# GpSimd waits for one batch's gathered rows before it gathers the next batch's, in layer 1 of a two-layer graph network

## The chip, the cores and the metric

One core of one Trainium2 chip. The metric is the time of one execution on the device in microseconds; lower is better.

## What is computed

The node table `x` has 100,000 rows of 256 floats, and there are 25,000 edges. Layer 0 adds normalised, weighted messages along the edges to the table; layer 1 sends each edge's two end rows through a small network and adds the mean per target node.

```python
deg = jnp.maximum(jax.ops.segment_sum(jnp.ones(dst.shape, jnp.float32), dst, num_segments=100000), 1.0)
deg_isqrt = deg ** (-0.5)
h = jnp.maximum(_layernorm(x), 0.0)
# layer 0: gather rows dst, scatter-add into rows src
x = x + deg_isqrt[:, None] * segment_sum((deg_isqrt[:, None] * h)[dst] * edge_weight[:, None], src)
# layer 1: gather both ends of every edge, scatter-add into rows dst
h = jnp.maximum(_layernorm(x), 0.0)
x_i, x_j = h[dst], h[src]
feat = jnp.concatenate([x_i, x_j - x_i], axis=-1)      # 25000 x 512
msg = jax.nn.relu(feat @ W1 + b1) @ W2 + b2            # 512 -> 512 -> 256
x = x + segment_sum(msg, dst) / (segment_sum(ones, dst) + 1e-08)
```

## The kernel before

The edges are cut into 50 batches (`NB`) of 4 tiles (`W`) of 125 edges. Layer 0 ends near 1000 us of the span; the rest is layer 1. There GpSimd issues 8 indirect gathers per batch (2 ends x 4 tiles). The first two batches' rows land in `ends`, from where VectorE takes them; the rows of the others land in one of two `stage_rows` buffers, SyncE stores them to `ends_d` in DRAM, and ScalarE's queue loads them back when their turn comes. All 50 batches are gathered before anything is scattered, since the scatters add into the same table. TensorE meanwhile runs the network batch after batch, and the sums per target row go to `sums_d` in DRAM. Once the last gathered rows are stored, SyncE loads the sums back into `stage_rows`, now used as four buffers (`BACK`), and GpSimd scatters them, 4 indirect DMAs per batch, and waits for each batch's to land before the next.

Of the kernel before, what the change touches and what calls it, by code (L numbers as in the profile page):

```python
# [5 lines left out]
def gnn_preln_two_layers(nc, x, src, dst, edge_weight, w1, b1, w2, b2, out):  # L6
# [28 lines left out]
    W = 4  # L35
# [22 lines left out]
    PREP_ROUNDS = 16  # L58
    RING0 = 26
    BACK = 4  # L60
    LEAD0 = 24
    DW = 4

# [13 lines left out]
    with ctx:  # L77
# [3 lines left out]
        def sem(name):  # L81
            return ctx.enter_context(nc.semaphore(name))
# [33 lines left out]
        with ExitStack() as stage:  # L116
# [65 lines left out]
            @block.sync  # L182
            def _(sp):

                sp.wait_ge(padded, 3)
                sp.dma_start(keys[0:EP, 0, :], src.rearrange("(p t) -> p t", t=T)).then_inc(edges_in, 16)
                sp.dma_start(keys[0:EP, 1, :], dst.rearrange("(p t) -> p t", t=T)).then_inc(edges_in, 16)
                sp.dma_start(weight[0:EP, :], edge_weight.rearrange("(p t) -> p t", t=T)).then_inc(edges_in, 16)
                sp.dma_start(w1_f[:], w1.rearrange("(k p) h -> p k h", p=P)).then_inc(weights_in, 16)
                sp.dma_start(w2_f[:], w2.rearrange("(k p) d -> p k d", p=P)).then_inc(weights_in, 16)  # L190
                sp.dma_start(b1_f[:], b1.rearrange("(k p) -> k p", p=P)).then_inc(weights_in, 16)
                for a in range(G):
                    sp.dma_start(b2_rows[:, a, :], b2.partition_broadcast(P)).then_inc(weights_in, 16)
                sp.wait_ge(zeroed, 1)
                sp.dma_start(spare_rows, zero_rows[:]).then_inc(rows_out, 16)
                for k in range(FLIGHT):
                    sp.dma_start(out_head[k], x_flat[k]).then_inc(bulk[k], 16)

                with sp.Fori(1, PREP_ROUNDS) as r:
                    for k in range(FLIGHT):  # L200
                        sp.wait_ge(bulk[k], 16 * r)
                        sp.dma_start(out_head[bass.ds(FLIGHT * r + k, 1)],
                                     x_flat[bass.ds(FLIGHT * r + k, 1)]).then_inc(bulk[k], 16)
# [154 lines left out]
        with ExitStack() as stage:  # L358
# [84 lines left out]
            def _(pool):  # L443
# [6 lines left out]
                def gather(b, j):  # L450
                    if j == 0 and b >= 2:

                        pool.wait_ge(normed_done, b + 1)
                    pool.indirect_dma_start(  # L454
                        out=rows[b % 2][:, j, :], out_offset=None, in_=x,
                        in_offset=bass.IndirectOffsetOnAxis(ap=row_idx[:, W * b + j:W * b + j + 1], axis=0))\
                        .then_inc(rows_in[b % 2], 16)
# [11 lines left out]
                def scatter_end(b):  # L469

                    pool.wait_ge(scattered, 16 * W * (b + 1))
                    pool.sem_inc(ring_free, 1)

                for b in range(LEAD0):
                    for j in range(W):
# [5 lines left out]

                left = W * (NB - LEAD0)
                for b in range(NB):
                    scatter(b)
                    for n in range(min(left, 5 * b // 2), min(left, 5 * (b + 1) // 2)):
                        gather(LEAD0 + n // W, n % W)
                    scatter_end(b)
# [317 lines left out]
        with ExitStack() as stage:  # L805
# [43 lines left out]
            ends_first = [sem(f"ends_first{q}") for q in range(2)]  # L849
            ends_in = [sem(f"ends_in{q}") for q in range(2)]  # L850
            staged = [[sem(f"staged{q}{end}") for end in range(2)] for q in range(2)]
# [30 lines left out]
            kept = [sem(f"kept{q}") for q in range(2)]  # L882
            back_in = [sem(f"back_in{k}") for k in range(BACK)]
            back_free = sem("back_free")
# [5 lines left out]
            def back(b):  # L890

                k = b % BACK
                return stage_rows[k // 2][:, k % 2 * W:(k % 2 + 1) * W, :]
# [9 lines left out]
            def _(sp):  # L903
# [14 lines left out]
                for b in range(NB):  # L918
                    sp.wait_ge(kept[b % 2], 16 * (b // 2 + 1))
                    if b >= BACK:  # L920
                        sp.wait_ge(back_free, b - BACK + 1)
                    sp.dma_start(back(b).rearrange("p j d -> p (j d)"), sums_d[b, :, :]).then_inc(back_in[b % BACK], 16)

            @block.gpsimd
            def _(pool):
                def gather(b, n):
                    end, j = n // W, n % W
                    if b >= 4 and j == 0:

                        pool.wait_ge(spilled[b % 2][end], 16 * (b // 2 - 1))  # L930
                    at = W * b + j
                    pool.indirect_dma_start(  # L932
                        out=(ends if b < 2 else stage_rows)[b % 2][:, n, :], out_offset=None, in_=out,
                        in_offset=bass.IndirectOffsetOnAxis(ap=keys[:, 1 - end, at:at + 1], axis=0))\
                        .then_inc(ends_first[b] if b < 2 else staged[b % 2][end], 16)

                def scatter(b, g):

                    if g == 0:
                        pool.wait_ge(back_in[b % BACK], 16 * (b // BACK + 1))  # L940
                        pool.wait_ge(e_target_ready, b + 1)
                    for j in range(G * g, G * g + G):
                        pool.indirect_dma_start(  # L943
                            out=out, out_offset=bass.IndirectOffsetOnAxis(ap=e_targets_all[:, b, j:j + 1], axis=0),
                            in_=back(b)[:, j, :], in_offset=None, compute_op=ALU.add)\
                            .then_inc(e_scattered, 16)

                def scatter_end(b, g):

                    if (g + 1) * G % DW == 0:  # L950
                        pool.wait_ge(e_scattered, 16 * G * (GROUPS * b + g + 1))
                    if g == GROUPS - 1:
                        pool.sem_inc(back_free, 1)

                for b in range(NB):
                    for n in range(2 * W):
                        gather(b, n)


                for q in range(2):  # L960
                    pool.wait_ge(ends_first[q], 16 * 2 * W)
                    for end in range(2):
                        pool.wait_ge(spilled[q][end], 16 * (HALF - 1))

                for b in range(NB):
                    for g in range(GROUPS):
                        scatter(b, g)
                        scatter_end(b, g)
# [375 lines left out]
```

## Time and profile before

| | before |
|---|---|
| time, median of 3 runs | 2219.08 us (2213.23 to 2220.51) |
| profiled execution | 2220.72 us, span 2218.9 us |
| TensorE busy | 1801.6 us (81%) |
| VectorE busy | 1569.3 us (71%) |
| ScalarE busy | 1028.6 us (46%) |
| GpSimd busy | 1276.3 us (58%) |
| L932, gathers of layer 1 into `stage_rows`, x384 | 385.1 us busy, mean 1003 ns |
| L943, scatters of layer 1, x200 | 321.9 us busy, mean 1609 ns, 363.9 us idle before them |
| TensorE busy, 1200 to 1300 us | 97.13 us |
| TensorE busy, 1900 to 2000 us | 99.43 us |

Busy times are sums over the whole span. An indirect DMA's time on GpSimd is the time of its issue; the rows land later.

### The profile page before, as it was taken

How to read it: one execution, taken by the hardware profiler on the slowest of the kernel's cores; microseconds unless marked ns; L12 is line 12 of the kernel's file. 1: busy time of each engine (PE TensorE's matmuls, PEld its weight loads, DVE VectorE, ACT ScalarE, POOL GpSimd, SP SyncE). 2: the span in 40 equal slices, each digit the busy share in tenths (PEclk: the TensorE clock that was granted, in tenths of full speed). 3: DMA queues.
4: the chain of work that ended last, by engine and by line, in shares of the span. 5: the costliest groups of instructions: out<-in, count | busy, mean ns of one | idle time of the engine just before them, and what ended most of it. 6: DMA issues, size and time to landing. Idle time of an engine off the chain costs nothing.

```text
span 2218.9 us, 47355 instructions
## 1 busy us (share of the span) xinstructions
PE 1801.6 (81%) x14820; PEld 1597.0 (72%) x14820; DVE 1569.3 (71%) x6006; ACT 1028.6 (46%) x2106; POOL 1276.3 (58%) x1024
## 2 busy tenths in 40 slices
PE   7958877875667656504899999999999999999995
PEld 2258877875667556503788888888888888989894
DVE  8969988986668666504677777777777777777772
ACT  0024444443334333303556565565655656566562
POOL 2033323478888878756777777775555555543233
PEclk9978999998888778856999999999999999999998
DMA  8999999555566656544888898888877777775554
GB/s 294 313 301 335 328 326 329 148 105 99 103 105 111 102 100 103 72 52 140 279 279 285 271 285 279 277 286 251 179 159 175 167 162 187 151 168 112 129 113 85
DMA packets 172043, 429.60 MB, mean 194 GB/s; under 512 B 30077, under 2 KB 95624, under 8 KB 165512
## 3 DMA queue, kind: packets, MB, share of 16 engines
q0 software_dynamic: 86400, 131.14, 32.8%
q1 hardware_dynamic: 35676, 181.94, 23.4%
q10 hardware_dynamic: 49936, 116.19, 16.7%
q8 instruction: 9, 0.15, 0.0%
q14 instruction: 22, 0.18, 0.0%
HBM read 299.05 MB, written 232.50 MB: 240 GB/s over the span
## 4 chain that ended last, share of the span: by engine, by line
PE 33%; DVE 8%; issue 5%; ACTq 3%; ACT 3%; POOL 1%; DMA 1%; DVEq 0%; POOLq 0%
PE ps_h L1269 18%; PE ps_s L1298 8%; PE ps_m L1283 5%; DVE e_moments L991 3%; PE ps_t L1256 2%; DVE out_sum L1063 2%; ACTq L1136 2%; ACT feat_hi L1159 2%; DVE feat_lo L1058 1%; ACT hid L1166 1%; DVE out_lo L1068 1%; ACTq L1128 1%; POOL ends L932 1%; ACTq L1178 1%; POOL table_out L943 0%
## 5 line engine op out<-in xcount | busy, mean ns | idle before, releaser
L943 POOL DMA_INDIRECT table_out<-stage_rows,e_targets_all x200 | 321.9, 1609 | 363.9 <-DMA stage_rows<-sums_d 140.8
L932 POOL DMA_INDIRECT stage_rows<-table_out,keys x384 | 385.1, 1003 | 117.0 <-issue 117.0
L464 POOL DMA_INDIRECT table_out<-sums_ring,targets_all x200 | 332.1, 1661 | 90.6 <-issue 61.9
L771 PE MATMUL ps_deg<-table,hot 128*128 128x128 bf16 x5600 | 330.4, 222 | 33.1 <-DVE hot L516 33.1
L771 PEld LDWEIGHTS ps_deg<-table,hot 128*128 128x128 bf16 x5600 | 321.9, 100 | 37.1 <-issue 23.5
L454 POOL DMA_INDIRECT rows<-in_x,row_idx x200 | 207.5, 1038 | 244.5 <-ACT normed L698 189.8
L1269 PE MATMUL ps_h<-feat_hi,w_hi 128*128 128x512 f32 x800 | 322.7, 403 | 24.7 <-ACT hid L1166 24.6
L785 PE MATMUL ps_sum<-msg_hi,same 128*128 128x260 f32 x800 | 158.0, 328 | 221.3 <-issue 214.0
L1269 PE MATMUL ps_h<-feat_lo,w_hi 128*128 128x512 f32 x800 | 317.7, 397 | 0.0
L1269 PE MATMUL ps_h<-feat_hi,w_lo 128*128 128x512 f32 x800 | 317.7, 397 | 0.0
L785 PEld LDWEIGHTS ps_sum<-msg_hi,same 128*128 128x128 f32 x800 | 134.3, 231 | 228.6 <-issue 228.5
L1283 PE MATMUL ps_m<-w_hi,hid_hi 128*128 128x256 f32 x800 | 232.0, 290 | 1.3 <-DVE hid_lo L1053 1.3
L1058 DVE TENSOR_TENSOR feat_lo<-ps_t,feat_hi 128x512 fp32r<-128x512 f32 x200 | 128.9, 686 | 143.6 <-ACT feat_hi L1159 143.6
L1283 PE MATMUL ps_m<-w_lo,hid_hi 128*128 128x256 f32 x800 | 223.3, 279 | 0.0
L1283 PE MATMUL ps_m<-w_hi,hid_lo 128*128 128x256 f32 x800 | 223.2, 279 | 0.0
L1152 ACT ACTIVATE ends<-ends,e_shift,e_rstd 128x256 f32<-128x256 f32 x400 | 211.1, 588 | 0.5 <-DVE e_shift L1006 0.5
L1269 PEld LDWEIGHTS ps_h<-feat_hi,w_hi 128*128 128x128 f32 x800 | 151.1, 189 | 78.4 <-ACT hid L1166 44.2
L1256 PE MATMUL ps_t<-ident,ends 128*128 128x128 f32 x800 | 105.5, 276 | 90.2 <-ACT ends L1152 86.3
L1269 PEld LDWEIGHTS ps_h<-feat_hi,w_lo 128*128 128x128 f32 x800 | 151.1, 189 | 36.5
L516 DVE TENSOR_SCALAR hot<-hi_row,hi_ident 128x1024 bf16<-128x1024 f16 x350 | 147.5, 492 | 41.9 <-DMA hi_row<-hi_rows 34.1
L1173 ACT ACTIVATE out_hi<-out_sum 128x512 fp32r<-128x512 f32 x100 | 63.2, 632 | 241.3 <-DVE out_sum L1063 241.3
L1269 PEld LDWEIGHTS ps_h<-feat_lo,w_hi 128*128 128x128 f32 x800 | 151.2, 189 | 30.2
(141 smaller groups left out, 3793.7 us busy)
## 6 DMA issues: line engine op xcount, KB each, us to landing
table_out<-in_x SPq DMA_DIRECT2D x400, 250.0 KB, 6.9
ends_d<-stage_rows SPq DMA_DIRECT2D x96, 512.0 KB, 3.8
ends<-ends_d ACTq DMA_DIRECT2D x96, 512.0 KB
sums_d<-e_sums ACTq DMA_DIRECT2D x50, 512.0 KB, 3.9
stage_rows<-sums_d SPq DMA_DIRECT2D x50, 512.0 KB, 4.0
hi_row<-hi_rows ACTq DMA_DIRECT2D x50, 256.0 KB
src_row<-src_rows ACTq DMA_DIRECT2D x50, 256.0 KB
dst_row<-dst_rows ACTq DMA_DIRECT2D x50, 256.0 KB, 5.6
```

The costliest lines, as they stand in the source:

```text
L454: pool.indirect_dma_start(out=rows[b % 2][:, j, :], out_offset=None, in_=x, in_offset=bass.IndirectOffsetOnAxis(ap=row_idx[:, W * b + j:W ...
L464: pool.indirect_dma_start(out=out, out_offset=bass.IndirectOffsetOnAxis(ap=targets_all[:, b, j:j + 1], axis=0), in_=sums_ring[:, b % RING0 ...
L771: last = nc.tensor.matmul(ps_deg[q][k][:, j * P:(j + 1) * P], hot[:, c, k, j * P:(j + 1) * P], table[:, c, part, :], start=(c == 0 and par ...
L785: nc.tensor.matmul(ps_sum[a][:, 0:CW], same[:, j, a * P:(a + 1) * P], msg_hi[:, j, :], start=(j == 0), stop=False)
L932: pool.indirect_dma_start(out=(ends if b < 2 else stage_rows)[b % 2][:, n, :], out_offset=None, in_=out, in_offset=bass.IndirectOffsetOnAx ...
L943: pool.indirect_dma_start(out=out, out_offset=bass.IndirectOffsetOnAxis(ap=e_targets_all[:, b, j:j + 1], axis=0), in_=back(b)[:, j, :], in ...
L1058: nc.vector.tensor_tensor(feat_lo[:, k, :], ps_t[k % 2][:], feat_hi[:, k, :].bitcast(fp32), ALU.subtract).then_inc(feat_lo_done, 1)
L1152: last = nc.scalar.activation(ends[q][:, r, :], ends[q][:, r, :], ACT.Relu, bias=e_shift[q][:, r:r + 1], scale=e_rstd[q][:, r:r + 1])
L1256: last = nc.tensor.transpose(ps_t[k % 2][:, j * P:(j + 1) * P], ends[q][:, end * W + j, c * P:(c + 1) * P], ident[:])
L1269: last = nc.tensor.matmul(ps_h[m % 2][:], w[:, k, m * P:(m + 1) * P], f[:, k, :], start=(k == 0 and n == 0), stop=(k == KF - 1 and n == 2))
L1283: last = nc.tensor.matmul(ps_m[g][:, a * D:(a + 1) * D], h[:, m, at:at + P], w[:, m, :], start=(m == 0 and n == 0), stop=(m == KH - 1 and ...
L1298: last = nc.tensor.matmul(ps_s[g][:, a % G * D:(a % G + 1) * D], peers[q][:, j, (a - w) * P:(a - w + 1) * P], part[:, j, :], start=(n == 0 ...
```

## The change

Ahead of every batch's gathers but the first's, GpSimd waits until all eight gathers of the batch before have landed. `BURST` is 1, so it does so at each of the 49 boundaries.

```diff
     BACK = 4
+    BURST = 1
     LEAD0 = 24
...
+                def gathers_landed(b):
+
+                    for end in range(2):
+                        if b < 2:
+                            pool.wait_ge(ends_first[b], 16 * 2 * W)
+                        else:
+                            pool.wait_ge(staged[b % 2][end], 16 * W * (b // 2))
+
+
                 for b in range(NB):
+                    if b > 0 and b % BURST == 0:
+                        gathers_landed(b - 1)
                     for n in range(2 * W):
                         gather(b, n)
```

## Rows read from the trace of the kernel before

**Rows 1.** One line of the kernel, L932: nanoseconds of an issue, first and last start.

```profile
L932 POOL DMA_INDIRECT stage_rows<-table_out,keys x384: 942/947/1732, 1024.4 to 1525.0; - x192
...
DMA to landing us min/median/max: 2.7/2.8/3.9
```

**Rows 2.** Timeline of GpSimd, batches 0, 1, 38, 39: start, length, instruction, idle before.

```profile
1539.67 1.86 POOL L943 DMA_INDIRECT table_out<-stage_rows,e_targets_all  x1 [13.49 <-DVE e_targets_all L1049]
...
1550.23 1.55 POOL L943 DMA_INDIRECT table_out<-stage_rows,e_targets_all  x1 [3.08 <-DMA table_out<-stage_rows,e_targets_all]
...
1979.30 1.55 POOL L943 DMA_INDIRECT table_out<-stage_rows,e_targets_all  x1 [5.23 <-DMA table_out<-stage_rows,e_targets_all]
1997.73 1.76 POOL L943 DMA_INDIRECT table_out<-stage_rows,e_targets_all  x1 [11.28 <-DMA stage_rows<-sums_d]
```

**Rows 3.** Timeline of GpSimd, the first scatters of batches 48 and 49.

```profile
2194.59 1.55 POOL L943 DMA_INDIRECT table_out<-stage_rows,e_targets_all  x1 [13.00 <-DMA stage_rows<-sums_d]
...
2204.83 1.55 POOL L943 DMA_INDIRECT table_out<-stage_rows,e_targets_all  x1 [3.09 <-DMA table_out<-stage_rows,e_targets_all]
```

## The prediction

> In layer 1's phase TensorE paces the kernel at about 22.6 us per batch, and is busy in nearly all of it. GpSimd works ahead of it with all 50 batches' gathers and only then scatters. It gathers a batch in about 10.2 us and issues the last gather at 1525.0, when TensorE is near batch 20, so the gathers themselves have much room [rows 1].
>
> The change adds a wait at 49 batch boundaries. Today the next gather starts 1.25 us after the last one of the batch. A gather lands 2.8 us after its issue [rows 1], and GpSimd needs roughly 0.7 us more from a landing to its next start: the scatter at 1550.23 shows the same kind of wait, 3.08 us idle [rows 2]. That is 3.5 us in place of 1.25, so 2.3 us a batch and about 113 us over the phase. No work is removed. At the start batch 1's rows come about 2.3 us later, which VectorE waits for before batch 0's features; I count 2 us of that on the path.
>
> The question is whether the scatters can absorb 113 us. Their backlog ran from 1539.67 to batch 38 at 1979.30, or 11.57 us a batch; from 1997.73 on each waits for its sums instead [rows 2]. The last two start at 2194.59 and 2204.83 [rows 3]. Moved by 113 us, the first starts near 1653, and batch 49 would start at 1653 + 49 x 11.57 = 2220. TensorE delivers the last sums for a start near 2197, so the backlog lasts to the very end. The final batches see fewer competing loads and go at 10.3 us each [rows 3], which takes 5 us back: 2215. Against 2204.83 that is 10 us, or 15 without the relief. The wait may cost somewhat more under contention, so I take 13 us.
>
> The strongest way to no slowdown: if landing waits cost only 1.9 us and the scatters keep 10.9 us a batch, the backlog ends in time and the kernel takes 2220 us.
>
> I predict 2232 us, 2220 to 2246 holding it 8 times in 10. Chances: faster 0.05, same 0.25, slower 0.70.

## The result and the profile after

The changed kernel takes 2309.5 us (median; 2298.38 to 2315.34) against 2218.86 us (2212.01 to 2222.92) for the kernel before, run beside it: a ratio of 1.0406, 95% interval 1.0386 to 1.0426. It is slower by 90.6 us; 13 us were forecast, and the range ended at 2246. The direction was right, the size was not.

The page of the profile, parts 1 and 2 and two rows of part 5 (the change moves L932 to L933 and L943 to L944):

```profile
span 2304.9 us, 47404 instructions
PE 1802.4 (78%) x14820; PEld 1597.8 (69%) x14820; DVE 1569.6 (68%) x6006; ACT 1028.2 (45%) x2106; POOL 1278.5 (55%) x1024
...
PE   7968777855765666118999999999999999999900
...
POOL 2032222588888888555555555555545555545565
...
L933 POOL DMA_INDIRECT stage_rows<-table_out,keys x384 | 386.9, 1008 | 307.4 <-issue 302.1
L944 POOL DMA_INDIRECT table_out<-stage_rows,e_targets_all x200 | 321.5, 1607 | 256.6 <-DMA table_out<-stage_rows,e_targets_all 153.4
```

Every engine is busy for as long as before, and TensorE ends when it did: its last sums start at 2191.2 us, against 2192.9 before (first the row of the trace before, then that of the trace after).

```profile
L1298 PE MATMUL ps_s<-out_hi,peers x800: 274/283/357, 1075.2 to 2192.9; 128*128 128x256 f32 x160
...
L1310 PE MATMUL ps_s<-out_hi,peers x800: 273/283/357, 1074.5 to 2191.2; 128*128 128x256 f32 x160
```

But TensorE's two last slices of the page are empty. The gathers' idle time went from 117.0 us to 307.4 us, and that of the scatters fell from 363.9 to 256.6 us. Time that GpSimd spent waiting for TensorE's sums near the end is now spent waiting among the gathers.

The timeline of GpSimd after shows the same turning points as [rows 2] and [rows 3] do for before: the last gather, the first scatters of batches 0 and 1, and those of batches 48 and 49.

```profile
1718.85 1.04 POOL L933 DMA_INDIRECT stage_rows<-table_out,keys  x1 [0.30 <-issue]
1729.91 1.62 POOL L944 DMA_INDIRECT table_out<-stage_rows,e_targets_all  x1 [10.01 <-DMA stage_rows<-sums_d]
...
1744.03 1.56 POOL L944 DMA_INDIRECT table_out<-stage_rows,e_targets_all  x1 [6.88 <-DVE e_targets_all L1061]
...
2280.64 1.55 POOL L944 DMA_INDIRECT table_out<-stage_rows,e_targets_all  x1 [3.17 <-DMA table_out<-stage_rows,e_targets_all]
...
2290.78 1.55 POOL L944 DMA_INDIRECT table_out<-stage_rows,e_targets_all  x1 [2.98 <-DMA table_out<-stage_rows,e_targets_all]
```

The gathers' starts run from 1003.6 to 1718.9 us, 715 us in place of 521 (1004.2 to 1525.0). The scatters start 190.2 us later (1729.91 against 1539.67) and need 560.9 us for 49 steps, 11.45 us a batch. No later batch waits for `stage_rows<-sums_d` any more: the backlog lasts to the end. Batch 49 starts 86.0 us later (2290.78 against 2204.83), and the span is 86.0 us longer.

### The profile page after: what moved, and what is told of

Its sections match the earlier page's. It is cut to its first block and busy times, and to the rows that moved or that the text cites. A ratio compares the mean times of both kernels' runs of the same rounds, so it can differ in the third digit from the quotient of the medians.

```text
span 2304.9 us, 47404 instructions
## 1 busy us (share of the span) xinstructions
PE 1802.4 (78%) x14820; PEld 1597.8 (69%) x14820; DVE 1569.6 (68%) x6006; ACT 1028.2 (45%) x2106; POOL 1278.5 (55%) x1024
## 5 line engine op out<-in xcount | busy, mean ns | idle before, releaser
L933 POOL DMA_INDIRECT stage_rows<-table_out,keys x384 | 386.9, 1008 | 307.4 <-issue 302.1
L944 POOL DMA_INDIRECT table_out<-stage_rows,e_targets_all x200 | 321.5, 1607 | 256.6 <-DMA table_out<-stage_rows,e_targets_all 153.4
L1065 DVE TENSOR_TENSOR hid_lo<-hid,hid_hi 128x512 fp32r<-128x512 f32 x200 | 137.7, 689 | 49.0 <-ACT hid_hi L1181 49.0
```

Source lines behind the costliest of these rows:

```text
L933: pool.indirect_dma_start(out=(ends if b < 2 else stage_rows)[b % 2][:, n, :], out_offset=None, in_=out, in_offset=bass.IndirectOffsetOnAx ...
L944: pool.indirect_dma_start(out=out, out_offset=bass.IndirectOffsetOnAxis(ap=e_targets_all[:, b, j:j + 1], axis=0), in_=back(b)[:, j, :], in ...
L1065: nc.vector.tensor_tensor(hid_lo[:, m, :], hid[m % 2][:], hid_hi[:, m, :].bitcast(fp32), ALU.subtract).then_inc(hid_lo_done, 1)
```

## Why a wait is longer than its cheapest case: the traces

The first two waits, and one in TensorE's steady stretch; start, length, instruction, idle before:

```profile
1015.94 0.94 POOL L933 DMA_INDIRECT ends<-table_out,keys  x1 [2.57 <-DMA ends<-table_out,keys]
...
1028.14 0.94 POOL L933 DMA_INDIRECT stage_rows<-table_out,keys  x1 [2.50 <-DMA ends<-table_out,keys]
...
1341.22 0.36 ACTq L1190 DMA_DIRECT2D sums_d<-e_sums  x1
1341.44 0.95 POOL L933 DMA_INDIRECT stage_rows<-table_out,keys  x1 [0.30 <-issue]
1341.82 0.34 ACTq L1140 DMA_DIRECT2D dst_row<-dst_rows  x1
1342.83 0.88 ACTq L1148 DMA_DIRECT2D ends<-ends_d  x2
1348.95 1.33 POOL L933 DMA_INDIRECT stage_rows<-table_out,keys  x1 [6.57 <-issue]
```

The first two cost 2.2 us more than the usual 0.30 us between gathers, which is what was forecast. The one at 1348.95 costs 6.3 us more. Here ScalarE's queue had just sent off all that it moves once a step: 512 KB of sums, the target keys to every partition (256 KB) and 1 MB of rows for TensorE. The same trace in two stretches; after the engines' busy times come the granted clock, the DMA engines' busy share and GB/s:

```profile
1341.00:1349.00 8.00, 7.80 (x34) 6.01 (x33) 5.13 (x21) 5.75 (x12) 1.13 (x3) 1.00 0.89 272
1351.00:1357.00 6.00, 6.00 (x53) 6.00 (x52) 3.90 (x13) 3.79 (x8) 4.78 (x5) 1.00 0.38 107
```

In the wait at 1348.95 the DMA engines are busy 0.89 of the time, in the stretch after it 0.38. "<-issue" hides what ended the wait, but SyncE's queue, which waits for the same rows to store them, shows it. First a boundary without a burst, then SyncE's store at the boundary of the burst (two stores of one line stand as x2):

```profile
1302.65 1.00 POOL L933 DMA_INDIRECT stage_rows<-table_out,keys  x1 [0.30 <-issue]
1304.21 1.94 SPq L910 DMA_DIRECT2D ends_d<-stage_rows  x2
1306.42 0.96 POOL L933 DMA_INDIRECT stage_rows<-table_out,keys  x1 [2.77 <-issue]
...
1348.36 8.49 SPq L910 DMA_DIRECT2D ends_d<-stage_rows  x2
```

At the boundary of the burst SyncE sent its store at 1348.36, 6.9 us after the last gather's issue and 0.6 us before GpSimd's next. So the last rows' landing ended the wait, not a staging buffer that came free.

Over 49 boundaries the idle time sums to 202.7 us, 4.14 us each; 13 of them are over 5 us. The long waits are those that meet the burst. At 12 boundaries ScalarE's load of the keys starts between 3.8 us before and 0.7 us after the start of the last gather; these 12 waits are 6.3 to 7.9 us, 7.11 us on average. At the other 37 it starts at least 5.9 us before or 1.4 us after; those waits are 2.5 to 5.3 us, 3.17 us on average.

## Experiments

**Theory A:** a boundary costs the landing of the last gathers, which shares the DMA engines with what other queues move; the scatters' backlog takes in about 100 us of it, and the rest reaches the end. Rivals: the stores and staging buffers set the waits (B), each wait costs the kernel its share (C), the wait instructions or the bound on gathers in flight cost in themselves (D). The phase below is from the first gather's start to the last's; it, the waits and the first scatter are from one trace of each kernel, and the times of the three kernels that cut the stores or the keys and sums are of one run each.

| kernel | phase | waits over 5 us | first scatter | time |
|---|---|---|---|---|
| before | 520.7 us | none | 1539.67 | 2218.86 us |
| changed | 715.3 us | 13 | 1729.91 | 2309.5 us |
| waits one batch behind | 522.9 us | none | 1550.79 | 2220.99 us |
| waits at every second batch | 618.0 us | 4 | 1639.84 | 2228.12 us |
| stores to `ends_d` a quarter | 705.8 us | 13 | 1725.5 | 2309.11 us |
| keys and sums a quarter | 701.3 us | 9 | 1718.5 | 2274.27 us |
| loads of `ends` a quarter | 688.4 us | 10 | 1706.7 | 2265.42 us |
| loads, keys and sums a quarter | 661.8 us | 1 | 1674.4 | 2225.0 us |

The kernel before, run beside these, took 2222.23 us (19 runs), and 2213.72 us (one run) beside the two that cut the keys and sums. The ratios below go by these.

### Wait for the batch before last

```diff
-                    if b > 0 and b % BURST == 0:
-                        gathers_landed(b - 1)
+                    if b > 1 and b % BURST == 0:
+                        gathers_landed(b - 2)
```

> The changed kernel, but ahead of batch b GpSimd waits for the rows of batch b-2 in place of b-1, with the same number of wait instructions (one boundary less). Theory A (what costs is the time in which GpSimd sits idle until the last rows have landed): these rows have landed some 10 us earlier, GpSimd does not stop, the gather phase stays near 521 us and the time is that of before, 2219 us within 0.3%. Rival D (the instructions of the waits, or the bound on how many gathers are in flight, cost in themselves): the phase is longer by tens of us, and the time over 2226 us.

Measured: 2220.99 us, 0.9996 of before (0.9984 to 1.0009). The phase is 522.9 us, and two gathers on either side of a boundary start 1.25 us apart as ever:

```profile
1275.25 0.95 POOL L933 DMA_INDIRECT stage_rows<-table_out,keys  x1 [0.30 <-issue]
1276.50 0.95 POOL L933 DMA_INDIRECT stage_rows<-table_out,keys  x1 [0.30 <-DMA stage_rows<-table_out,keys]
```

The wait instructions are free when the rows have landed, and D falls as far as they go. Its other half, the bound on gathers in flight, is not tested by this: in all these kernels, the one before too, from the fifth batch on the gathers into a staging buffer wait until the rows of the batch before last, which lay in it, are stored. The added waits ask for what was certain already.

### Wait at every second boundary

```diff
-    BURST = 1
+    BURST = 2
```

> The changed kernel with BURST 2: GpSimd waits at 24 boundaries in place of 49. Theory A (the scatters' backlog can take in about 100 us of delay, and only what is beyond it reaches the end): 24 waits of 3.9 us net are 94 us, the scatters start near 1635, and the last batch's would start at 1635 + 49 x 11.5 = 2199 against 2205 before, so the end hardly moves: 2217 to 2227 us. Rival C (each wait costs the kernel its share, by delaying the rows that TensorE needs or by stretching everything alike): half of the 90 us, about 2264 us.

Measured: 2228.12 us, 1.0022 of before (1.0007 to 1.0036), 1 us over the range of A and far below C's 2264. The phase grew by 97.3 us, 4.05 us for each of 24 waits. The first scatter and that of batch 49:

```profile
1639.84 1.62 POOL L944 DMA_INDIRECT table_out<-stage_rows,e_targets_all  x1 [11.13 <-DMA stage_rows<-sums_d]
...
2212.99 1.55 POOL L944 DMA_INDIRECT table_out<-stage_rows,e_targets_all  x1 [3.16 <-DMA table_out<-stage_rows,e_targets_all]
```

The scatters took 573.2 / 49 = 11.70 us each, a little more than A's 11.5, so that the backlog just reached the end. 100 us of delay at the first scatter moved batch 49's by 8 us, and 5.4 us of both are only a later start of the phase in this trace (first gather at 1009.68 us, against 1004.25); the 190 us of the change moved it by 86. The slack is near 100 us, and beyond it the delay counts almost in full. C falls.

### Short loads of `ends`

```diff
-                        act.dma_start(ends[q][:, end * W:(end + 1) * W, :].rearrange("p j d -> p (j d)"),
-                                      ends_d[bass.ds(b, 1), :, end * W * D:(end + 1) * W * D]
+                        act.dma_start(ends[q][:, end * W:end * W + 1, :].rearrange("p j d -> p (j d)"),
+                                      ends_d[bass.ds(b, 1), :, end * W * D:(end * W + 1) * D]
```

> The changed kernel, but ScalarE's queue loads only the first of the four tiles of each end back from ends_d (128 KB a load in place of 512 KB); the other three tiles keep older rows, so this part of the result is left out. Theory A (the wait at a boundary is long because the last gathers share the DMA engines with the 1 MB that is loaded for TensorE once a step): the 13 or so long waits of about 7 us go, the 49 waits fall from 4.2 us to near 2.7 us, the gather phase takes about 640 us in place of 715, the scatters start near 1655, and they go nearer to 10.3 us a batch, so that TensorE sets the end again: 2220 to 2230 us. Rival B (the length of the wait comes from something else at the boundary, such as the store of the staged rows or the free staging buffer): the waits keep their lengths, the scatters start near 1730, and the kernel takes 2250 us or more.

Measured: 2265.42 us, 1.0183 of before (1.016 to 1.0206); the phase is 688.4 us, 27 us shorter, not 75. A as stated missed: the long waits shrank to between 5.3 and 5.9 us but did not go, and the time is over 2250 us, as B had it, though the waits did not keep their lengths. The loads are one part of it.

### Short stores to `ends_d`

```diff
-                                         stage_rows[q][:, end * W:(end + 1) * W, :].rearrange("p j d -> p (j d)"))\
+                                         stage_rows[q][:, end * W:end * W + 1, :].rearrange("p j d -> p (j d)"))\
...
-                                      ends_d[bass.ds(b, 1), :, end * W * D:(end + 1) * W * D]
-                                      .rearrange("o p w -> (o p) w")).then_inc(ends_in[q], 16)
+                                      x[end * W * P:(end + 1) * W * P, :].rearrange("(p j) d -> p (j d)", j=W))\
+                            .then_inc(ends_in[q], 16)
```

> The changed kernel, but SyncE stores only the first of the four tiles of each end to ends_d (128 KB in place of 512 KB), and ScalarE's queue loads the same number of bytes from x in place of ends_d, so layer 1 works on wrong rows: that part of the result is left out. Theory A (the loads lengthen the wait): the long waits of about 7 us once a step stay, the gather phase takes 690 to 715 us, and the scatters start near 1720. Rival B (the stores lengthen it, or the buffer that they free): the waits fall to near 2.7 us each, the phase takes about 640 us and the scatters start near 1655.

Measured: a phase of 705.8 us, 10 us shorter, with 13 waits over 5 us as before, and one time of 2309.11 us. The waits that meet the burst are as long as with whole stores, 7.2 us on average; the others fell from 3.17 to 2.84 us. B falls as the main reason. (The loads fetch as many bytes as before, but from `x`.)

### The rest of the burst

Two kernels cut the sums' store and the keys' load to a quarter too, the first with the short loads above, the second with whole ones. In both SyncE's late loads read `x` and the scatters go to spare rows, which touches nothing before the last gather.

```diff
-                    act.dma_start(dst_row[q][:], dst_rows[bass.ds(b, 1), :].partition_broadcast(P))\
+                    act.dma_start(dst_row[q][:, 0:P], dst_rows[bass.ds(b, 1), 0:P].partition_broadcast(P))\
...
-                    act.dma_start(sums_d[bass.ds(b, 1), :, :].rearrange("o p w -> (o p) w"),
-                                  e_sums[q][:].rearrange("p j d -> p (j d)")).then_inc(kept[q], 16)
+                    act.dma_start(sums_d[bass.ds(b, 1), :, 0:D].rearrange("o p w -> (o p) w"),
+                                  e_sums[q][:, 0, :]).then_inc(kept[q], 16)
```

> The changed kernel with all that ScalarE's queue moves once a step cut to a quarter: the loads of ends, the store of the sums, and the load of the target keys to every partition. SyncE loads rows of x in place of the sums, and all scatters go to the spare rows, so layer 1's result is left out. Theory A, widened (a wait at a boundary that meets this burst is long, whatever part of the burst it is): the long waits go, all 49 waits are 2.5 to 3.5 us, and from the first gather to the last the phase takes 640 to 660 us (521 before, 715 with the change, 688 with short loads of ends alone). Rival E (once a step something else holds up the last rows' landing, not the traffic): one wait per step stays over 5 us and the phase stays near 688 us. The end of the kernel is of no use here, since the scatters differ.

Measured: 661.8 us, 53.5 us shorter than with the change, 2 us over A's range. Of 49 waits one is over 5 us, and the other six that meet a step's burst are 4.0 to 4.9 us, not under 3.5:

```profile
1321.44 0.96 POOL L934 DMA_INDIRECT stage_rows<-table_out,keys  x1 [4.94 <-issue]
...
1334.13 0.94 POOL L934 DMA_INDIRECT stage_rows<-table_out,keys  x1 [2.87 <-issue]
...
1347.18 0.94 POOL L934 DMA_INDIRECT stage_rows<-table_out,keys  x1 [2.63 <-issue]
```

E's forecast, 688 us, fails by 26 us.

> The complement: the loads of ends are whole again, and only the store of the sums and the load of the target keys are cut to a quarter (the scatters and SyncE's loads as in the run beside it). If the parts of the burst add up, the phase is shorter than 715 us by what the run beside it gains beyond the 27 us of the short loads: 680 to 695 us. If the store and the keys alone make the waits long, it falls to near 650 us; if they have no part in it, it stays at 710 to 715 us.

Measured: 701.3 us, 14 us shorter. None of the three outcomes was met: 14 + 27 = 41 us is less than the 53.5 us of both together. Much of that is how many boundaries happen to meet a burst, which every change of pace shifts. Counted as met is a wait with the keys' load started from 4.2 us before to 0.7 us after the last gather's start; every other wait is at least 0.7 us outside of that:

| kernel | waits that met the burst | their mean | mean of the others |
|---|---|---|---|
| changed | 12 | 7.11 us | 3.17 us |
| keys and sums a quarter | 11 | 6.22 us | 3.13 us |
| loads of `ends` a quarter | 10 | 5.53 us | 2.98 us |
| loads, keys and sums a quarter | 7 | 4.46 us | 2.79 us |

A wait that met the burst became shorter by 0.9, 1.6 and, with both parts cut, 2.65 us: per wait the parts nearly add up.

## Why the prediction was right in direction and wrong in size

**The main cause.** The waits made GpSimd's gather phase 195 us longer (715.3 against 520.7 us), and the scatters that may only follow it had room for about 100 us of that. The kernel's last scatters start 86.0 us later, and the span is 86.0 us longer. Waiting for the batch before last, which had already landed, with one boundary less and otherwise as many wait instructions, gave 2220.99 us, no change; so the idle time until landing is the cost, not the instructions.

**What bounds the kernel: right for before, and the change swaps it.** TensorE's last sums start at 2191.2 us, 1.7 us from where they did. The forecast that the backlog of scatters would outlast TensorE held, by far more than was thought. The 2 us that were counted for the later rows of batch 1 at the start do not show at TensorE's end.

**The step that failed: "2.3 us a batch and about 113 us over the phase".** It took one landing time, 2.8 us, for all 49 boundaries. Measured, a boundary adds 3.84 us on average (4.14 us idle where 0.30 was usual), 188 us in all, and the phase grew by 195 us. The first two boundaries, before TensorE's steady stretch, do add 2.2 to 2.3 us, so the way from a landing to the next gather was priced right and the landing under load was not. But once per TensorE step ScalarE's queue sends some 1.8 MB, and the DMA engines are then busy 0.89 of the time: the last gather issued at 1341.44 had landed only at 1348.4, 6.9 us later. Of the 87 us that lie between 195 us and 49 x 2.2 = 108 us, 55 are in the 12 waits that meet this burst (7.11 us in place of 2.5), 25 in the other 37 (3.17 us on average), and 7 outside the waits at boundaries.

With the burst cut to a quarter of its bytes the phase was 53.5 us shorter, one trace of each kernel: 7 waits met it, at 4.46 us on average, and the others were 2.79 us. Part of the 53.5 us is that fewer waits met a burst; with 12 that meet it as before, the shorter waits alone give 12 x 2.65 + 37 x 0.38 = 46 us (an estimate from these means). So the traffic of ScalarE's queue is shown to be about half of the 87 us. With the stores of the staged rows cut alone the phase was 10 us shorter, and only the waits away from the burst shrank, to 2.84 us. Even with the burst cut to a quarter, 33 us over the 108 stay. A quarter of each transfer was still there, and the gathers' own seven companions were not varied; whether the transfers meet in the DMA engines or in the memory behind them no run separates.

The Trainium skill, "DMA: Bandwidth & Descriptors", section "Issuing engines are not separate DMA queues", says that transfers started by ScalarE, SyncE or GpSimd run on the same 16 DMA engines and interleave; its section "Queues, rings and completion order" adds that each of these engines takes the queues in turn, a packet at a time. The traces agree with the first as far as they go: cutting only ScalarE's transfers shortened GpSimd's waits that meet them from 7.1 to 4.5 us. No run here shows the turns.

**How the row misled.** The landing row of line L932 (2.7/2.8/3.9 us, least, median, most) covers all 400 gathers of layer 1 by its name. But the trace tells a landing only for the 16 gathers into `ends`, issued from 1004.2 to 1023.1 us. From 1026 us on, the same view of the trace before has 383 gathers and no landing:

```profile
L932 POOL DMA_INDIRECT stage_rows<-table_out,keys x383: 942/947/1732, 1025.6 to 1525.0; - x192
its engine sat idle before it (us, times) until:
  issue: 116.7, 383
who waited for it (us, times):
```

The stretch of the 16 was a quiet one. Two stretches of the trace before; the last three numbers are the granted clock, the DMA engines' busy share and GB/s:

```profile
1000.00:1050.00 50.00, 20.43 (x100) 17.27 (x101) 21.72 (x77) 17.05 (x32) 35.08 (x36) 0.65 0.48 143
...
1300.00:1400.00 100.00, 97.80 (x613) 86.32 (x612) 73.21 (x224) 62.64 (x122) 76.83 (x77) 1.00 0.88 283
```

From 1100 to 1500 us the DMA engines were 0.83 to 0.88 busy, and the row does not speak for that. After the change it has the same three numbers, while GpSimd's waits for a landing run to 7.9 us. The scatters' own row, 3.7/4.0/9.4 us, and their idle times, 3.1 us at one batch and 5 to 6 us at the next, were in the trace before:

```profile
1563.40 1.55 POOL L943 DMA_INDIRECT table_out<-stage_rows,e_targets_all  x1 [6.02 <-DMA table_out<-stage_rows,e_targets_all]
```

The prediction used such waits for the scatters' pace and not for the gathers' landing.

**The backlog's pace: right.** 11.57 us a scattered batch was carried over; 11.45 us was measured. The slack that followed from it was right too: with waits at every second boundary only, the phase grew by 97 us and the kernel took 2228.12 us, 1.0022 (1.0007 to 1.0036) of the 2222.23 us that the kernel before took beside it, where half of the change's slowdown would have been near 2267. With 190 us in place of 113 at the first scatter, the same sum gives 1729.9 + 49 x 11.57 = 2297 for batch 49, against 2290.8 measured.

**The added 3 us for contention** (the sum gave 10 us, and 13 were forecast) was the place where the error could have been caught: they are a guess for a term of the gather phase that measured some 80 us (195 in place of 113), and the range, which ended 14 us above the forecast, was drawn as if the sum's multiplier of 49 did not apply to it.

## What to carry to other kernels

- A wait for a transfer costs its landing time under the traffic of that stretch, and it is multiplied by the number of waits. Price it from waits of the same kind in the same stretch (here the scatters', 3 to 6 us), not from a landing row whose samples lie in a quieter stretch. Look at the times at which a row's samples were taken.
- An engine that runs ahead of the bottleneck has a slack that can be computed: rate of the later work, its start, and when the bottleneck delivers the last input. Below it a delay is nearly free (97 us of it cost 0.2% of the time), beyond it each microsecond counts almost in full.
- If a bound on transfers in flight is needed, wait for an older one: one batch further back cost nothing here, where the staging buffers enforced that order already.

## What the runs showed that was not expected

- The keys, 256 KB read from one 2 KB row for every partition, take 6.0 us to land (median), longer than the 512 KB store of the sums with 3.7 us, in the gather phase of the changed kernel. Both are in the burst; which of the two weighs more on the gathers was not separated.
- Cutting ScalarE's loads of rows from 1 MB to 256 KB a step took only 27 us off a phase that stays 168 us longer than before; the size of one transfer is not a measure of what it costs those beside it.
